# Attention over gathered rows: eight of a chunk's thirteen pairs of tiles weighted by ScalarE instead of VectorE

## The chip, the cores and the metric

One core of a Trainium2 chip runs the whole program. The metric is the device time of one execution in microseconds (us). Three executions of the kernel before took 2979.33 us in the median, 2975.68 to 2980.93.

## The reference

The program computes four graph layers over 3125 nodes of 128 features and E = 103125 edges, sorted by destination. The change lies in the last, a graph attention layer of H = 4 heads of C = 32 channels:

```python
xl = (x @ W_lin.T).reshape(N, H, C)
alpha = leaky_relu((xl[dst]*att_src).sum(-1) + (xl[src]*att_dst).sum(-1) + (ef*att_edge).sum(-1), 0.2)
amax = segment_max(alpha, dst)
e = exp(alpha - amax[dst])
alpha = e / (segment_sum(e, dst)[dst] + 1e-16)
out = segment_sum(xl[src] * alpha[..., None], dst)
```

So for each edge the source's row of 128 numbers is fetched, each head's 32 channels are multiplied by that head's exponential, and the results are added up by destination.

## The kernel before

Edges are taken in tiles of P = 128, one edge to a partition. K = 26 tiles make a chunk, and there are IT = 31 chunks. Two tiles make a pair, so a chunk has PAIRS = 13 of them, numbered 0 to 12. In the attention layer five engines work on successive chunks, each engine through its own list in a fixed order, held together by semaphores.

- **POOL** (`gather_rows`, gathers on L586) issues 26 indirect DMAs per chunk. Each fetches 128 rows of `tab3` (128 features and 4 scores) into one tile of `xg3[s]`; there are two such buffers, used in turn (s = 0, 1). A chunk's gathers are cut into six parts (`RELEASE`). Ahead of each part POOL waits until the pairs of the chunk two back, which lie in the same place, have been weighted (`s_xw`).
- **ACT** (`weights`), for chunk i: copies links between tiles (L756), waits until all gathers of chunk i have landed (`s_xg[s]`), copies the indices of chunk i + 2 (`next_indices`, L724), copies for chunk i + 2 the table blocks that PE picks target scores from, in two halves of 13 small copies (`copy_targets`, L751, each half with its block numbers loaded into registers and a wait for PE's pick before last), then waits for the exponents (`s_dif`) and writes the exponentials `e_two[:, s]` (L764).
- **DVE** (`chunk`) has per pair a `tile_pair`: two one-hot tiles of 128x256 (L1243) and then one product of the pair's gathered rows and exponentials, 128x256, into `xw3` (L1334). Between the pairs of chunk i stand the steps that make the exponents of chunk n = i + 1: one-hots for picking target scores (L1225), `take_half` (L1230), `add_scores` (L1265, which waits for all gathers of chunk n), running maxima (L1272 to L1306), exponents (L1311 to L1318). Pairs 0 to 2 of chunk n are done at the end of chunk i (`first_pairs`, after the factor of L1341).
- **PE** (`chunk`) adds each tile into PSUM with a matmul of the one-hot tile by the weighted rows (L1721) and one by the exponentials (L1722). Ahead of pairs 2 and 3 it picks a half of chunk i + 2's target scores (L1673), ahead of pair 4 it transposes the next chunk's scores (L1685), which need that chunk's gathers, and ahead of pairs 5, 6, 7 and 11 it does further small steps of that chain (L1690 to L1710).

The xw3 buffer holds one chunk; a pair of chunk i may be written once PE has used the same pair of chunk i - 1.

Of the kernel before, what the change touches and what calls it, by code (L numbers as in the profile page):

```python
# [26 lines left out]
ACT = mybir.ActivationFunctionType  # L27
# [8 lines left out]
H, C = 4, 32  # L36
ED = 16
R = 8
NB = 26
NPAD = NB * P  # L40
K = 26
IT = 31
T = K * IT
HK = K // 2
# [34 lines left out]
PAIRS = K // 2  # L79
SLOT = K + 2  # L80
LEAD = 3
RELEASE = ((0, 4), (4, 8), (8, 12), (12, 16), (16, 20), (20, 26))


def mm(n):

    return n * T
# [19 lines left out]
def build(nc, x, src, dst, ea, et, w0, b0, wrel, wself, bself, wlin, wedge, attsrc, attdst, attedge,  # L107
          bias, gamma, beta, out):
    ctx = ExitStack()
    with ctx:  # L110
# [3 lines left out]
        def sem(name):  # L114
            return ctx.enter_context(nc.semaphore(name))
# [66 lines left out]
        below = arena[:, 4 * NPAD:5 * NPAD].rearrange("p (b d) -> p b d", d=D)  # L182
# [9 lines left out]
        xw3 = arena[:, 0:K * D].rearrange("p (k d) -> p k d", d=D)  # L192
        xg3 = [carve(K * ROW).rearrange("p (k w) -> p k w", w=ROW) for _ in range(2)]
# [6 lines left out]
        e_two = carve(2 * (H * K + H)).rearrange("p (s n) -> p s n", s=2)  # L200
# [30 lines left out]
        lfb = sb("lfb", [1, 2, T], BF)  # L231
# [84 lines left out]
        s_ea = [sem(f"edge_attr_loaded{k}") for k in range(2)]  # L316
        s_eau = sem("edge_attr_used")
        s_xw = sem("rows_weighted")
        s_tp = sem("block_turned")
        s_lt = sem("turned_copied")  # L320
        s_mo = sem("block_multiplied")
# [203 lines left out]
        @block.gpsimd  # L525
        def _(pool):
            pool.iota(io_p[:, :], [[0, 1]], base=0, channel_multiplier=1).then_inc(s_io, 1)
            pool.iota(io_w[:, :], [[1, 256]], base=0, channel_multiplier=0).then_inc(s_io, 1)
            pool.memset(ones[:, :], 1.0).then_inc(s_io, 1)
            pool.memset(zeros[:, :], 0.0).then_inc(s_io, 1)  # L530
            pool.memset(zero_w[:, :], 0.0).then_inc(s_io, 1)
            pool.iota(io_c[:, :], [[1, HI * W]], base=0, channel_multiplier=0).then_inc(s_io, 1)
            pool.memset(ones_b[:, :], 1.0).then_inc(s_io, 1)


            def gather(r, n, m, table, indices):

                with pool.Fori(0, IT) as i:
                    for half in range(2):

                        pool.wait_ge(r.mm, mm(n) + i * K + HK * (half + 1))
                        pool.sem_inc(s_held, 1)
                        pool.tensor_copy(idx_buf[:, half * HK:(half + 1) * HK],
                                         indices[:, bass.ds(i * K + half * HK, HK)]).then_inc(r.ix, 1)
                        pool.wait_ge(r.ix, 2 * IT * m + 2 * i + half + 1)
                        pool.sem_inc(s_held, 1)
                        for k in range(half * HK, (half + 1) * HK):
                            pool.indirect_dma_start(
                                out=xg[:, k, :], out_offset=None, in_=table,
                                in_offset=bass.IndirectOffsetOnAxis(ap=idx_buf[:, k:k + 1], axis=0)  # L550
                            ).then_inc(r.g[k // r.share], 16)

            fits = take_flag(pool)
            with pool.If(fits == 0):
                for n in range(2):
                    pool.wait_ge(s_tabs, 16 * (n + 1))
                    gather(slow, n + 1, n, tabs[n], idx)
            for k, t in enumerate(s_t2):
                pool.wait_ge(t, 16 * len(range(k, LIVE, STAGES)))

            def gather_relations(i, s):

                pool.wait_ge(s_ixr, i + 1)
                for half in range(2):
                    pool.wait_ge(main.mm, i * K + HK * (half + 1))
                    pool.sem_inc(s_held, 1)
                    for k in range(half * HK, (half + 1) * HK):
                        pool.indirect_dma_start(  # L568
                            out=xg[:, k, :], out_offset=None, in_=tab2,
                            in_offset=bass.IndirectOffsetOnAxis(ap=idx_two[:, s, k:k + 1], axis=0)  # L570
                        ).then_inc(main.g[k // main.share], 16)
            with pool.Fori(0, IT // 2) as j:
                for s in range(2):
                    gather_relations(2 * j + s, s)
            gather_relations(IT - 1, 0)

            pool.wait_ge(s_tabr, 16 * len(TABLE3))

            def gather_rows(i, s):

                pool.wait_ge(s_ixr, IT + i + 1)
                for part in RELEASE:
                    pool.wait_ge(s_xw, PAIRS * i + part[1] // 2)
                    pool.sem_inc(s_held, 1)
                    for k in range(*part):
                        pool.indirect_dma_start(  # L586
                            out=xg3[s][:, k, :], out_offset=None, in_=tab3,
                            in_offset=bass.IndirectOffsetOnAxis(ap=idx_two[:, s, k:k + 1], axis=0)
                        ).then_inc(s_xg[s], 16)
            with pool.Fori(0, IT // 2) as j:  # L590
                for s in range(2):
                    gather_rows(2 * j + s, s)
            gather_rows(IT - 1, 0)


        @block.scalar
        def _(act):
# [125 lines left out]
            def next_indices(i, s):  # L723
                act.activation(idx_two[:, s, :], idx[:, bass.ds(i * K, K)], ACT.Copy).then_inc(s_ixr, 1)  # L724
# [14 lines left out]

            sdst3_rows = sdst3[:, :, :, :].rearrange("p b n h -> p (b n h)")  # L740

            def copy_targets(t):

                for q in range(2):
                    blocks = nc.values_load_multi_w_load_instructions(
                        b0_row[0:1, bass.ds(t, 1), 0, q * HK:(q + 1) * HK].rearrange("p o k -> p (o k)"),
                        engines=(mybir.EngineType.Activation,), min_val=0, max_val=NB - 2,
                        skip_runtime_bounds_check_because="blocks are below NB - 1")[1]
                    act.wait_ge(s_qmm, 2 * t + q + 1)
                    for x, b in enumerate(blocks):  # L750
                        last = act.activation(picked[:, q * HK + x, :], sdst3_rows[:, bass.ds(b * (3 * H), 6 * H)], ACT.Copy)  # L751
                    last.then_inc(s_tg, 1)

            def weights(i, s, j, more=True):

                act.activation(brk2[:, :, :, 1:K + 1], lfb[:, :, bass.ds(i * K, K)].unsqueeze(2).broadcast_to([1, 2, H, K]),  # L756
                               ACT.Copy).then_inc(s_d0, 1)
                if more:
                    act.wait_ge(s_xg[s], 16 * K * (j + 1))
                    next_indices(i + 2, s)  # L760
                    copy_targets(i + 2)
                act.wait_ge(s_dif, 2 * i + 2)
                act.wait_ge(main.mm, mm(1) + K * i)
                act.activation(e_two[:, s, :], dif, ACT.Exp).then_inc(s_exp, 1)  # L764
            act.wait_ge(ready["level2"], 1)
            act.wait_ge(s_b0, 32)
            act.wait_ge(ready["score_tables"], 1)
            with act.Fori(0, IT // 2 - 1) as j:
                for s in range(2):
                    weights(2 * j + s, s, j)  # L770
            weights(IT - 3, 0, IT // 2 - 1)
            weights(IT - 2, 1, IT // 2 - 1, more=False)
            weights(IT - 1, 0, IT // 2, more=False)
            for k, g in enumerate(G4):
                group_std(4, G4, k)
                for b in range(g.start, g.stop):
# [7 lines left out]
        def _(dve):  # L784
# [55 lines left out]
            dve.sem_inc(s_of, 2)  # L840
            dve.sem_inc(s_qd, 1)
            dve.sem_inc(s_eau, 2)
            dve.sem_inc(s_xw, K)


            for n in range(3):
# [395 lines left out]
            def onehot(i, k):  # L1242
                dve.tensor_scalar(oh3[:, k, :], wide[:, :], rel[:, bass.ds(i * K + k, 1)], None,  # L1243
                                  ALU.is_equal).then_inc(main.oh, 1)
# [81 lines left out]
            def tile_pair(i, s, p):  # L1326

                dve.wait_ge(main.mm, mm(1) + K * i + 2 * p + 2)
                for k in (2 * p, 2 * p + 1):
                    if k > 0:  # L1330
                        onehot(i, k)
                two = slice(2 * p, 2 * p + 2)
                e = e_two[:, s, 0:RG].rearrange("p (h k) -> p k h", k=K)
                dve.tensor_tensor(xw3[:, two, :].rearrange("p k (h c) -> p k h c", c=C),  # L1334
                                  xg3[s][:, two, 0:D].rearrange("p k (h c) -> p k h c", c=C),
                                  e[:, two, :].unsqueeze(3).broadcast_to([P, 2, H, C]), ALU.mult).then_inc(s_xw, 1)
# [124 lines left out]
        def _(pe):  # L1461
# [250 lines left out]
            def chunk(i, s, chain=True, targets=True):  # L1712
# [11 lines left out]
                for k in range(K):  # L1724
# [17 lines left out]
                        regs = load_tiles(i, k)  # L1742
                    b, reaches = (r[k % 4] for r in regs)
                    if k % 2 == 0:
                        pe.wait_ge(s_xw, K + PAIRS * i + k // 2 + 1)
                    with pe.If(reaches > 0):
                        add(k, b, 1)
                    add(k, b, 0).then_inc(main.mm, 1)
# [43 lines left out]
```

## Time and profile before

| | us |
|---|---|
| median of three executions | 2979.33 |
| the profiled execution's own time | 2980.62 |
| its span, first to last instruction | 2978.8 |
| attention layer, first gather to last matmul, about | 1779 to 2936 |
| POOL busy over the span | 1643.3 |
| PE busy over the span | 2133.5 |
| DVE busy over the span | 1620.0 |
| ACT busy over the span | 534.8 |

The span runs from the first instruction to the last; the 1.8 us around it belong to the execution's time. Busy time of an engine is the sum of its instructions, overlaps counted once. "Idle before" is time in which the engine stood still ahead of an instruction, and behind the arrow stands what ended it; "issue" means that nothing in the profile ended it. An x2 or x13 behind a row means so many instructions merged into one row. The granted PE clock is in parts of full speed.

### The profile page before, as it was taken

The page shows a single profiled execution, that of the slowest core. Times are in us where ns is not written, and L with a number is a line of the kernel's source. Part 1 is how long each engine was busy: PE and PEld are TensorE (multiplying, and loading weights), DVE is VectorE, ACT ScalarE, POOL GpSimd, SP SyncE. Part 2 cuts the span into 40 slices and gives each one's busy share as a digit, 9 for nine tenths or more (in the row PEclk, how much of TensorE's full clock was granted, in tenths as well). Part 3 has the DMA queues.
Part 4 walks back from the last instruction along what each step waited for, and adds up shares of the span by engine and source line. Part 5 has one row for each costly group of instructions (what it writes and reads, how often), then busy time and mean ns, then how long its engine had stood idle before and what let it go on. Part 6 is the DMA issues. An engine that isn't in the chain of part 4 may idle for free.

```text
span 2978.8 us, 51816 instructions
## 1 busy us (share of the span) xinstructions
PE 2133.5 (72%) x13727; PEld 1824.7 (61%) x13728; DVE 1620.0 (54%) x4446; ACT 534.8 (18%) x1565; POOL 1643.3 (55%) x1623
## 2 busy tenths in 40 slices
PE   2999798976667666666766653777777777777774
PEld 1444487964556655556656643777777777677774
DVE  7999765655434434333433453555555555555556
ACT  3777833321000000000000011111111111111102
POOL 0000000003777777777777737777777777777760
PEclk7999799988676667676666665555555555555555
DMA  3000000016222222222222223222222222222210
GB/s 60 0 0 0 0 1 1 0 43 180 57 58 60 59 59 58 61 58 58 60 59 58 55 75 77 72 71 73 72 74 77 75 72 72 72 71 72 60 43 22
DMA packets 184795, 163.51 MB, mean 55 GB/s; under 512 B 136958, under 2 KB 151019, under 8 KB 184747
## 3 DMA queue, kind: packets, MB, share of 16 engines
q0 software_dynamic: 51584, 107.40, 15.1%
q1 hardware_dynamic: 133163, 55.53, 7.5%
q8 instruction: 24, 0.39, 0.1%
q14 instruction: 24, 0.20, 0.0%
HBM read 146.00 MB, written 16.82 MB: 55 GB/s over the span
## 4 chain that ended last, share of the span: by engine, by line
POOL 40%; PE 23%; issue 18%; DVE 7%; DMA 4%; PEld 3%; ACT 3%; SPq 0%; DVEq 0%; POOLq 0%; ACTq 0%; PEldq 0%
POOL arena L568 22%; POOL arena L586 17%; PE ps L1627 7%; PE ps L1721 6%; PEld ps L1563 3%; PE ps L1563 3%; DMA arena<-tab,idx_two 3%; PE ps L1722 2%; PE ps L1519 1%; PE ps L1602 1%; ACT arena L669 1%; DVE arena L1243 1%; DVE arena L791 1%; DVE arena L1334 1%; ACT arena L641 1%
## 5 line engine op out<-in xcount | busy, mean ns | idle before, releaser
L568 POOL DMA_INDIRECT arena<-tab,idx_two x806 | 775.7, 962 | 955.5 <-issue 949.4
L586 POOL DMA_INDIRECT arena<-tab,idx_two x806 | 865.8, 1074 | 291.0 <-issue 283.4
L1519 PE MATMUL ps<-arena 128*128 128x128 f32 x3224 | 682.3, 385 | 345.0 <-DMA arena<-tab,idx_two 243.6
L1519 PEld LDWEIGHTS ps<-arena 128*128 128x128 f32 x3224 | 603.5, 283 | 424.1 <-issue 424.1
L1721 PE MATMUL ps<-arena 128*128 128x128 f32 x1660 | 639.5, 489 | 96.0 <-DVE ps L1353 48.0
L942 DVE TENSOR_SCALAR arena<-wide,rel 128x256 f32<-128x256 f32 x806 | 252.6, 387 | 559.4 <-PE ps L1519 559.3
L1721 PEld LDWEIGHTS ps<-arena 128*128 128x128 f32 x1660 | 445.2, 328 | 112.3 <-issue 109.5
L1722 PEld LDWEIGHTS ps<-arena 128*128 128x128 f32 x1660 | 453.5, 333 | 0.0
L1722 PE MATMUL ps<-arena 128*128 128x4 f32 x1660 | 354.7, 284 | 0.0
L1627 PE MATMUL ps<-arena 128*128 128x350 bf16 x806 | 265.7, 479 | 20.3 <-ACTq L654 15.4
L1243 DVE TENSOR_SCALAR arena<-wide,rel 128x256 f32<-128x256 f32 x806 | 253.3, 351 | 2.8
L1563 PEld LDWEIGHTS ps<-arena 128*128 128x128 bf16 x3750 | 210.8, 98 | 6.7 <-issue 6.5
L1563 PE MATMUL ps<-arena 128*128 x3750 | 211.4, 220 | 4.9 <-DVEq L1033 4.9
L669 ACT ACTIVATE arena<-ps 128x350 f32 x403 | 197.5, 490 | 77.0 <-PE ps L1630 41.0
L956 DVE TENSOR_TENSOR arena<-Hn 128x1400 bf16<-128x1400 f16 (+1 forms) x217 | 181.0, 834 | 20.3 <-PE ps L1630 5.8
L712 ACT ACTIVATE idx_two<-hidx 128x26 int32 (+1 forms) x31 | 6.8, 224 | 957.1 <-PE ps L1519 957.1
L1334 DVE TENSOR_TENSOR arena<-arena 128x256 f32<-128x256 f32 x403 | 170.0, 422 | 0.0
L1685 PE MATMUL ps<-ident,arena 128*104 128x128 f32 x31 | 14.1, 454 | 204.8 <-DVE arena L1230 181.5
L1265 DVE TENSOR_TENSOR arena<-arena 128x104 f32<-128x104 f32 x31 | 10.6, 342 | 259.4 <-DMA arena<-tab,idx_two 259.4
L724 ACT ACTIVATE idx_two<-idx 128x26 int32 (+1 forms) x31 | 6.9, 224 | 766.3 <-DMA arena<-tab,idx_two 700.4
L1685 PEld LDWEIGHTS ps<-ident,arena 128*104 128x104 f32 x31 | 5.0, 163 | 207.5 <-DVE arena L1230 177.9
L1627 PEld LDWEIGHTS ps<-arena 128*128 128x128 bf16 x806 | 65.4, 118 | 101.6 <-ACT arena L669 45.2
(233 smaller groups left out, 1859.3 us busy)
## 6 DMA issues: line engine op xcount, KB each, us to landing
arena<-tab,idx_two POOLq DMA_INDIRECT x1612, 2.5
arena<-dst_lo_row SPq DMA_DIRECT2D x31, 832.0 KB
tab<-arena SPq DMA_DIRECT2D x25, 512.0 KB, 2.6
arena<-in_edge_attr_dram SPq DMA_DIRECT2D x30, 208.0 KB
arena<-in_dst_dram SPq DMA_DIRECT2D x4, 338.0 KB
out_dram<-X SPq DMA_DIRECT2D x2, 576.0 KB
tab<-arena SPq DMA_DIRECT2D x2, 528.0 KB, 3.8
WR<-in_L_gnn_W_rel_dram SPq DMA_DIRECT2D x1, 512.0 KB, 4.6
```

The costliest lines, as they stand in the source:

```text
L568: pool.indirect_dma_start(out=xg[:, k, :], out_offset=None, in_=tab2, in_offset=bass.IndirectOffsetOnAxis(ap=idx_two[:, s, k:k + 1], axis= ...
L586: pool.indirect_dma_start(out=xg3[s][:, k, :], out_offset=None, in_=tab3, in_offset=bass.IndirectOffsetOnAxis(ap=idx_two[:, s, k:k + 1], a ...
L669: act.activation(count[:, :, bass.ds(base, W)], ps[:, (p % 8) * BK:(p % 8) * BK + HI * W].rearrange("p (w b) -> p b w", b=HI), ACT.Copy).t ...
L942: dve.tensor_scalar(oh[:, k, :], wide[:, :], rel[:, bass.ds(i * K + k, 1)], None, ALU.is_equal).then_inc(r.oh, 1)
L956: dve.tensor_tensor(pair_oh[q], wide_pair[:, :, 0:n], code16[:, bass.ds(i * K + 4 * q, n)].unsqueeze(1).broadcast_to([P, HI * W, n]), ALU. ...
L1243: dve.tensor_scalar(oh3[:, k, :], wide[:, :], rel[:, bass.ds(i * K + k, 1)], None, ALU.is_equal).then_inc(main.oh, 1)
L1334: dve.tensor_tensor(xw3[:, two, :].rearrange("p k (h c) -> p k h c", c=C), xg3[s][:, two, 0:D].rearrange("p k (h c) -> p k h c", c=C), e[: ...
L1519: return pe.matmul(acc[:, bass.ds(b * P + w * P, P)], one, xg[:, k, :], start=False, stop=False, skip_group_check=True)
L1563: last = pe.matmul(acc[:, o:o + P], slabs[h][:, c:c + P], parts[:, m, bass.ds(row, P)], start=False, stop=False, skip_group_check=True)
L1627: pe.matmul(ps[:, bank:bank + HI * W], src_oh[k // 4][:, :, k % 4], pair_oh[k // 4][:, :, k % 4], start=(k % 2 == 0), stop=False)
L1721: pe.matmul(acc[:, bass.ds(b * P + w * P, P)], one, xw3[:, k, :], start=False, stop=False, skip_group_check=True)
L1722: return pe.matmul(ps[:, bass.ds(b * H + (LIVE * P + w * H), H)], one, e[:, k, :], start=False, stop=False, skip_group_check=True)
```

## The change

Pairs 3 to 10 (`BY_SCALAR`) are weighted by ACT, pairs 0, 1, 2, 11 and 12 (`BY_VECTOR`) still by DVE. DVE keeps the one-hots of all pairs. ACT's weighting of one pair is eight activations, one for each of two tiles and four heads, of 128x32 numbers each with the exponential as a scale per partition. ACT's list is rearranged: what it did for chunk n now holds the weighting of chunk n - 1, and the block copies for chunk n + 2 stand ahead of the wait for the gathers of chunk n. POOL waits at each of its six release points for two semaphores instead of one, and PE ahead of a pair of ACT's for the one-hots and for ACT.

```diff
+BY_SCALAR = (3, 4, 5, 6, 7, 8, 9, 10)
+BY_VECTOR = tuple(p for p in range(PAIRS) if p not in BY_SCALAR)
...
                 for part in RELEASE:
-                    pool.wait_ge(s_xw, PAIRS * i + part[1] // 2)
+                    pairs = part[1] // 2
+                    pool.wait_ge(s_xw, len(BY_VECTOR) * i + sum(p < pairs for p in BY_VECTOR))
+                    pool.wait_ge(s_xa, len(BY_SCALAR) * i + sum(p < pairs for p in BY_SCALAR))
                     pool.sem_inc(s_held, 1)
...
+            def weigh(i, s, j, p):
+
+                act.wait_ge(s_exp, i + 1)
+                act.wait_ge(s_xg[s], 16 * K * (j + 1))
+                act.wait_ge(main.mm, mm(1) + K * i + 2 * p + 2)
+                for k in (2 * p, 2 * p + 1):
+                    for h in range(H):
+                        c = slice(h * C, (h + 1) * C)
+                        last = act.activation(xw3[:, k, c], xg3[s][:, k, c], ACT.Copy, scale=e_two[:, s, h * K + k:h * K + k + 1])
+                last.then_inc(s_xa, 1)
+
+            def weights(n, s, j, more=True, weighing=None):
 
                 for q in range(2):
...
+                    if weighing is not None:
+                        weigh(*weighing, 3 + q)
+                    if more:
+                        copy_targets(n + 2, q)
+                if weighing is not None:
+                    weigh(*weighing, 5)
+                act.activation(brk2[:, :, :, 1:K + 1], lfb[:, :, bass.ds(n * K, K)].unsqueeze(2).broadcast_to([1, 2, H, K]),
                                ACT.Copy).then_inc(s_d0, 1)
                 if more:
                     act.wait_ge(s_xg[s], 16 * K * (j + 1))
-                    next_indices(i + 2, s)
-                    copy_targets(i + 2)
-                act.wait_ge(s_dif, 2 * i + 2)
-                act.wait_ge(main.mm, mm(1) + K * i)
+                    next_indices(n + 2, s)
+                if weighing is not None:
+                    for p in BY_SCALAR[3:]:
+                        weigh(*weighing, p)
+                act.wait_ge(s_dif, 2 * n + 2)
+                act.wait_ge(main.mm, mm(1) + K * n)
                 act.activation(e_two[:, s, :], dif, ACT.Exp).then_inc(s_exp, 1)
...
+            weights(0, 0, 0)
             with act.Fori(0, IT // 2 - 1) as j:
                 for s in range(2):
-                    weights(2 * j + s, s, j)
...
+                    weights(2 * j + s + 1, 1 - s, j + s, weighing=(2 * j + s, s, j))
...
+            for p in BY_SCALAR:
+                weigh(IT - 1, 0, IT // 2, p)
...
                 for k in (2 * p, 2 * p + 1):
                     if k > 0:
                         onehot(i, k)
+                if p in BY_SCALAR:
+                    return
...
                     if k % 2 == 0:
-                        pe.wait_ge(s_xw, K + PAIRS * i + k // 2 + 1)
+                        p = k // 2
+                        if p in BY_SCALAR:
+                            pe.wait_ge(main.oh, mm(1) + K * i + k + 2)
+                            pe.wait_ge(s_xa, len(BY_SCALAR) * (i + 2) + BY_SCALAR.index(p) + 1)
+                        else:
+                            pe.wait_ge(s_xw, len(BY_VECTOR) * (i + 2) + BY_VECTOR.index(p) + 1)
```

## Rows read from the trace of the kernel before

**Rows 1.** Windows: stretch, busy us (x count) per engine, clock, DMA
```profile
2317.00:2353.00 36.00, 27.01 (x146) 26.29 (x146) 19.98 (x66) 3.94 (x29) 27.88 (x27) 0.50 0.28 73
1779.00:2890.00 1111.00, 794.13 (x4306) 770.07 (x4306) 601.34 (x1967) 132.81 (x856) 865.31 (x806) 0.50 0.28 72
2890.00:2936.00 46.00, 41.04 (x190) 40.42 (x191) 22.64 (x81) 1.57 (x2) 0.52 (x1) 0.50 0.02 4
```

**Rows 2.** Page, part 5: busy, mean ns | idle before, releaser
```profile
L568 POOL DMA_INDIRECT arena<-tab,idx_two x806 | 775.7, 962 | 955.5 <-issue 949.4
...
L586 POOL DMA_INDIRECT arena<-tab,idx_two x806 | 865.8, 1074 | 291.0 <-issue 283.4
...
L1334 DVE TENSOR_TENSOR arena<-arena 128x256 f32<-128x256 f32 x403 | 170.0, 422 | 0.0
```

**Rows 3.** Timeline of POOL after 2317: start, us, engine, line, [idle before]
```profile
2319.94 1.70 POOL L586 DMA_INDIRECT arena<-tab,idx_two  x1 [0.30 <-issue]
...
2325.69 1.97 POOL L586 DMA_INDIRECT arena<-tab,idx_two  x1 [0.30 <-issue]
...
2330.77 1.59 POOL L586 DMA_INDIRECT arena<-tab,idx_two  x1 [0.30 <-issue]
...
2335.16 0.94 POOL L586 DMA_INDIRECT arena<-tab,idx_two  x1 [0.30 <-issue]
...
2340.17 1.20 POOL L586 DMA_INDIRECT arena<-tab,idx_two  x1 [0.30 <-issue]
```

**Rows 4.** Timeline of POOL: first and last row of two lengths
```profile
1887.69 1.69 POOL L586 DMA_INDIRECT arena<-tab,idx_two  x1 [0.30 <-issue]
...
2824.47 1.69 POOL L586 DMA_INDIRECT arena<-tab,idx_two  x1 [0.30 <-issue]
...
1857.70 1.97 POOL L586 DMA_INDIRECT arena<-tab,idx_two  x1 [0.30 <-issue]
...
2830.22 1.97 POOL L586 DMA_INDIRECT arena<-tab,idx_two  x1 [0.30 <-issue]
```

**Rows 5.** Timeline of DVE: weightings and one-hots beside those gathers
```profile
2319.90 0.58 DVE L1243 TENSOR_SCALAR arena<-wide,rel 128x256 f32<-128x256 f32 x2
...
2320.40 0.41 DVE L1334 TENSOR_TENSOR arena<-arena 128x256 f32<-128x256 f32 x1
...
2325.92 0.59 DVE L1243 TENSOR_SCALAR arena<-wide,rel 128x256 f32<-128x256 f32 x2
...
2326.42 0.42 DVE L1334 TENSOR_TENSOR arena<-arena 128x256 f32<-128x256 f32 x1
...
2335.51 0.42 DVE L1334 TENSOR_TENSOR arena<-arena 128x256 f32<-128x256 f32 x1
```

**Rows 6.** Timeline of DVE: scores of chunks 0, 14 and 30
```profile
1815.71 0.34 DVE L1265 TENSOR_TENSOR arena<-arena 128x104 f32<-128x104 f32 x1 [16.36 <-DMA arena<-tab,idx_two]
...
2317.57 0.34 DVE L1265 TENSOR_TENSOR arena<-arena 128x104 f32<-128x104 f32 x1 [8.52 <-DMA arena<-tab,idx_two]
...
2892.41 0.34 DVE L1265 TENSOR_TENSOR arena<-arena 128x104 f32<-128x104 f32 x1 [11.12 <-DMA arena<-tab,idx_two]
```

**Rows 7.** Waits, 2000 to 2800 us: total, times, longest
```profile
DVE arena L1265 <- DMA arena<-tab,idx_two: 168.9, 22, 8.6
...
PE ps L1685 <- DVE arena L1230: 131.0, 22, 6.8
```

**Rows 8.** Timeline of ACT: block copies, exponential, a later normalisation
```profile
2323.23 1.59 ACT L751 ACTIVATE picked<-sdst 128x24 bf16 x13 [2.80 <-issue]
...
2328.52 0.29 ACT L764 ACTIVATE arena<-arena 128x108 f32<-128x108 f32 x1 [3.69 <-DVE arena L1318]
...
2944.38 3.57 ACT L623 ACTIVATE arena<-arena,st 128x128 f32<-128x128 f32 x9 [0.59 <-DVEq L788]
```

**Rows 9.** Timeline of PE: factor of the chunk ahead, and picking a half
```profile
2333.99 0.58 PE L1709 MATMUL ps<-arena 1*128 1x4 f32 x2
...
2343.82 0.50 PE L1673 MATMUL ps<-picked,arena 128*128 128x24 bf16 x13
```

More of the change, by code:

```diff
@@ L318, in build @@
         s_xw = sem("rows_weighted")
+        s_xa = sem("rows_weighted_by_act")
         s_tp = sem("block_turned")
@@ L740, in _ @@
             sdst3_rows = sdst3[:, :, :, :].rearrange("p b n h -> p (b n h)")
-            def copy_targets(t):
-                for q in range(2):
[L745 to L752, printed above, removed]
@@ L754, in weights, with copy_targets @@
-            def weights(i, s, j, more=True):
-                act.activation(brk2[:, :, :, 1:K + 1], lfb[:, :, bass.ds(i * K, K)].unsqueeze(2).broadcast_to([1, 2, H, K]),
+            def copy_targets(t, q):
+                blocks = nc.values_load_multi_w_load_instructions(
+                    b0_row[0:1, bass.ds(t, 1), 0, q * HK:(q + 1) * HK].rearrange("p o k -> p (o k)"),
+                    engines=(mybir.EngineType.Activation,), min_val=0, max_val=NB - 2,
+                    skip_runtime_bounds_check_because="blocks are below NB - 1")[1]
+                act.wait_ge(s_qmm, 2 * t + q + 1)
+                for x, b in enumerate(blocks):
+                    last = act.activation(picked[:, q * HK + x, :], sdst3_rows[:, bass.ds(b * (3 * H), 6 * H)], ACT.Copy)
+                last.then_inc(s_tg, 1)
@@ L767, in _ @@
             act.wait_ge(ready["score_tables"], 1)
+            weights(0, 0, 0)
             with act.Fori(0, IT // 2 - 1) as j:
                 for s in range(2):
-                    weights(2 * j + s, s, j)
-            weights(IT - 3, 0, IT // 2 - 1)
-            weights(IT - 2, 1, IT // 2 - 1, more=False)
-            weights(IT - 1, 0, IT // 2, more=False)
+                    weights(2 * j + s + 1, 1 - s, j + s, weighing=(2 * j + s, s, j))
+            weights(IT - 2, 1, IT // 2 - 1, more=False, weighing=(IT - 3, 0, IT // 2 - 1))
+            weights(IT - 1, 0, IT // 2, more=False, weighing=(IT - 2, 1, IT // 2 - 1))
+            for p in BY_SCALAR:
+                weigh(IT - 1, 0, IT // 2, p)
             for k, g in enumerate(G4):
@@ L842, in _ @@
             dve.sem_inc(s_eau, 2)
-            dve.sem_inc(s_xw, K)
+            dve.sem_inc(s_xw, 2 * len(BY_VECTOR))
+            dve.sem_inc(s_xa, 2 * len(BY_SCALAR))
             for n in range(3):
```

## The prediction

> **What bounds the kernel now.** Read the windows first [rows 1]. Over the whole attention layer, 1111 us, POOL is busy 865 us with 806 instructions, PE 794, DVE 601 and ACT only 133. PE's clock is granted at 0.50, the 1.2 GHz level, in both the sample chunk and the layer. No engine is full by these sums, so the groups come next. POOL's gathers take 1.074 us each, and of the 291.0 us in which POOL stood still before them 283.4 were ended by nothing but its own issue [rows 2]: the timeline shows this as a steady 0.30 us ahead of each gather, also ahead of the first of a release part (2319.94 is a chunk's fifth, 2325.69 its ninth, 2340.17 its nineteenth) [rows 3]. 806 x (1.074 + 0.30) is 1108 us, the whole layer. So POOL issues gathers back to back, and its waits for weighted rows cost nothing. The other engines wait for it: DVE 7.7 us per chunk (168.9 / 22) for gathers to land, and PE 6.0 us per chunk (131.0 / 22) ahead of L1685, which hangs behind that landing [rows 7]. The layer's pace is that of the landings, chunk 0 at 1815.71 and chunk 30 at 2892.41: 1076.7 / 30 = 35.9 us a chunk [rows 6].
>
> Now the same gather's length. The undisturbed one takes 0.94 us [rows 3], so 26 x (0.94 + 0.30 + 0.01 of rounding) = 32.5 us would be a chunk's bare issue. The 3.4 us above it are gathers that take longer: 1.70, 1.97, 1.59, 1.20 us [rows 3]. Laid beside DVE's timeline they explain themselves [rows 3, 5]. The gather of 2325.69 ends at 2327.66. DVE ran two one-hots from 2325.92 and then the weighting L1334 until 2326.84, and 2326.84 + 0.82 is the gather's end. The gather of 2319.94 ends at 2321.64, and L1334 of the pair before ended at 2320.81: 0.83 again. So a gather that meets a DVE instruction early in its life stands still until DVE's run of instructions is over, and does its last 0.83 us then. It is no certainty: the gather at 2335.16 overlaps L1334 at 2335.51 and takes 0.94. Because every chunk's chain is started by the landing, which is POOL's own, the two engines repeat the same figure: 26 rows of 1.69 or 1.70 us and 25 rows of 1.97 or 1.98 us, over the chunks from first to last [rows 4].
>
> **The change, part by part.** *DVE's eight weightings removed.* 8 x 0.422 = 3.4 us of DVE per chunk [rows 2], 105 us in all. DVE waits for landings anyway, so this by itself is worth nothing. What counts is how much of the 3.4 us of stretched gathers goes with it. Of the 3.4 the rows show 0.75 (pair 7, the 1.70 us gather), 1.02 (pair 9, 1.97), 0.64 (pair 11, 1.59) and 0.25 (2340.17, at L1225); the last 0.7 are stretches of 0.3 or less. I replay the chunk with L1334 struck out of pairs 6 to 10. Pair 7: the one-hots end 0.3 us sooner and only they stand there; the gather that met them at their start meets their end, 0.1 instead of 0.75. From here POOL is 0.65 us earlier against PE's steps, which don't move. Pair 8: its one-hots can now be met, 0 to 0.6, take 0.3. Pair 9: POOL arrives during the scans or just behind the 0.6 us of one-hots, take 0.1 for 1.02. Pair 11 keeps its weighting, but the run ahead of it is 0.4 us shorter, take 0.5 for 0.64. Pairs 0 to 2, three runs of 1.0 us with their weighting still in, are met by gathers today without a stretch; with POOL's phase shifted one may be hit, take 0.3. The 0.25 and the small 0.7 stay. Sum 0.1 + 0.3 + 0.1 + 0.5 + 0.3 + 0.95 = 2.25 us against 3.4: 1.15, call it 1.2 us saved per chunk. Bounds: all stretches gone is 3.4, and all of them moved elsewhere is 0; if the phase falls badly it is below nothing, three stretches of 0.75 at pairs 0 to 2 against the 1.77 of pairs 7 and 9, that is -0.5. I take 1.2, the replay. Weighting and gathering overlap in some 29 chunks: 29 x 1.2 = 35 us.
>
> A rule bears on this. The Trainium skill (SBUF — State Buffer, on engine ports) says that VectorE and GpSimd share a port pair as an exclusive lock, which a VectorE instruction with two SBUF inputs takes only against a GpSimd instruction that reads SBUF. If gathers counted as writers only, L1334 could never stretch one and this part would be worth 0. The trace contradicts that reading: the stretch of 1.02 us goes on to the end of L1334, not of the one-hots [rows 3, 5].
>
> *ACT's weighting added.* 64 activations of 128x32 per chunk. No row shows one of this form. Thirteen copies of 128x24 without a scale take 1.59 us, 0.12 each; nine of 128x128 with scale and bias per partition take 3.57, 0.40 each [rows 8]. I take 0.21: its width is that of the first. That makes 8 x 0.21 + 0.1 = 1.8 us a pair, 14.4 a chunk (8.5 to 26 at the two ends), on an engine that is busy 3.9 of 36 us [rows 1]. The sum of it is harmless; its place matters. Count from a landing. The exponential comes at +10.9 [rows 6, 8], pair 3 is weighted by +13. PE picks the first half of the chunk after next at +26.3 [rows 6, 9], for which ACT must wait before it overwrites the copies. Then: copies 1.6, pair 4 1.8, registers for the next half 2.8 [rows 8], copies 1.6, pair 5 1.8, links 0.4: +36.3. The next landing is at +35.9 before, +34.7 after, so ACT is 1.6 us late at it. That costs nothing: PE needs 29.9 us for 13 pairs and all its small steps (35.9 less 6.0), 2.3 a pair, and is at pair 11 at +16.4 [rows 6, 9], hence at pair 6 not before +5 and at pair 10 not before +14. ACT has pair 6 at 1.6 + 0.2 + 1.8 = +3.6 and pair 10 at +10.8. The exponential moves from +10.9 to about +11.2, wanted by PE at +16.4. Without that cover ACT's lateness would add to each chunk one to one; 3.3 us more of it reach PE's need, and PE's waiting (6.0 less the 1.2 saved) takes up another 4.8.
>
> The Trainium skill (ScalarE: Activation LUTs, rules for kernel authors) speaks against this move: multiplications belong on VectorE, up to about three times faster in bf16. Here the trace would make it 1.7 us for 0.42 per pair, and the rule looks at the engine's time alone; it changes the sum only where ACT gates PE. By the page's 93 ns for each per-partition operand an activation would be about 0.12 + 0.093 + 0.007 = 0.22 us, an estimate.
>
> *POOL's second wait.* 6 x 31 = 186 more waits in POOL's queue, with the 26 gathers of a chunk behind them. A release part's wait and semaphore step lie today within the same 0.30 us as no wait at all [rows 3], so I take 0; the other end is one more 0.30 each, 56 us. Below nothing is excluded. Are they met? A part needs pairs of the chunk two back. Pairs 4 and 5, the tightest, are ready 2 us after the landing at the latest, and POOL comes to their release (the ninth gather, 2325.69) at +8.1; pairs 6 and 7 are ready by +5.4 and wanted behind +13.2 (2330.77, the twelfth gather) [rows 3].
>
> *PE's additional waits*, 8 a chunk, between 0 and 0.3 us each, lie in its 6.0 us. *Block copies ahead of the landing*: their semaphore is wanted by PE a chunk later, so they gain and cost 0. The indices for POOL come up to 2 us later, 30 us ahead of their use. *Tail*: from the last landing to the last matmul PE is busy 41 of 46 us [rows 1], and ACT at 1.8 us a pair starts its pairs at +11 while PE is still in the chunk before: unchanged within 1 us. *Head*: chunk 0 has no weighting beside its gathers, 0.
>
> **Sum.** 2980.6 - 35 = 2945.6 for an execution like the profiled one, which lies 1.3 us above the median of the runs; against the median 2944.
>
> **Rivals.** *Nearly all stretches go.* With 3.4 us less in DVE's list the figure may settle on a phase without hits, 2.0 to 3.4 us a chunk: 58 to 99 us, 2921 down to 2880, middle 2905. For it: at pairs 0 to 2 the gathers already pass between DVE's instructions. Against: 13 runs of one-hots and five weightings remain to be met.
>
> *The stretches only move*, a saving between -0.5 and 0.6 us: 2962 to 2994, middle 2972. For it: two engines locked in phase; three whole runs of 1.0 us at pairs 0 to 2 are free of hits today. Against: less time on DVE in all, 5 weightings in place of 13.
>
> *The second wait shows* (slower): each of 186 waits adds its own time to POOL's queue, in the one engine without slack. At 0.30 it is 56 - 35 = 21 us over the time before, 3000. It turns the sign from 0.19 us each. Against: the same 0.30 with and without a wait now.
>
> *ACT gates PE* (slower): if one activation takes 0.40 us, a pair is 3.3, ACT is ready at 26.3 + 1.6 + 3.3 + 2.8 + 1.6 + 3.3 + 0.4 = +39.3, and pair 10 is weighted 16.7 us behind that, at 56.0 less the period P after the next landing. PE wants it at +14.1 and has P - 29.9 to wait, so P = (56.0 - 14.1 + 29.9) / 2 = 35.9: the gain is gone, and from here it turns slower. At 0.5 a pair is 4.1, P = 38.7, and 29 x 2.8 = 81 us are lost, 3060. Against: the small copies' 0.12.
>
> **How the numbers follow.** Forecast case (0.6 to 2.0 us a chunk, 2922 to 2962) 0.60; nearly all go 0.13; only move 0.16; second wait 0.07; ACT gates 0.04. What a measurement can tell from no change is 0.2%, 6 us. Faster: 0.60 + 0.13 + 0.08 of the moving case = 0.81; within 6 us: 0.05 of the moving case and 0.02 of the second wait, 0.07; slower 0.12. The range 2912 to 2980 leaves out half of the second case, the upper end of the third and most of the last two, about 0.2.
>
> **What would show it.** Right: L586 mean near 1.03 instead of 1.074, its idle still 0.30 and issue-ended; the rows of 1.97 gone; landings 34.7 us apart; ACT's activations 0.2 us apart; L1685's wait for PE near 5 us. Wrong: waits of POOL on ACT or 0.4 us ahead of parts; PE waiting for ACT at L1721; rows of 1.7 or more at pairs 0 to 2 or 11.

## The result, and the profile after

The changed kernel took 2906.19 us in the median of 4 runs (2902.14 to 2909.0), the kernel before 2977.51 beside it. The ratio is 0.9765, with a 95% interval of 0.975 to 0.978: 70 us faster, where 35 were forecast. The time lies 6 us below the range. With 2.4 us saved per chunk the outcome is that of the rival "nearly all stretches go" (2.0 to 3.4 us a chunk, middle 2905).

First the page of the changed kernel, part 5: busy us and mean ns of one | idle us before them. L591 is the gathers (before L586), L766 ACT's weighting, L1270 the one-hots (before L1243).

```profile
L591 POOL DMA_INDIRECT arena<-tab,idx_two x806 | 793.3, 984 | 290.8 <-issue 274.7
...
L766 ACT ACTIVATE arena<-arena 128x32 f32<-128x32 f32 x1984 | 431.7, 305 | 5.5 <-PE ps L1751 3.3
...
L1270 DVE TENSOR_SCALAR arena<-wide,rel 128x256 f32<-128x256 f32 x806 | 250.6, 351 | 1.5
```

The gathers are 72.5 us shorter in all (865.8 to 793.3) [rows 2], 0.984 us each for 1.074. POOL's idle time is what it was, 291 us, ended by issue. That one group is the whole result: the span fell by 71.8 us, 2978.8 to 2907.0. Outside the gathers nothing moved: the first landing is 1.1 us later, and from the last landing to the end of the span it is 86.5 us (86.4 before). Next DVE's timeline with the scores of chunks 0, 15 and 30, each right behind its landing.

```profile
1816.82 0.34 DVE L1292 TENSOR_TENSOR arena<-arena 128x104 f32<-128x104 f32 x1 [16.25 <-DMA arena<-tab,idx_two]
...
2318.80 0.34 DVE L1292 TENSOR_TENSOR arena<-arena 128x104 f32<-128x104 f32 x1 [5.07 <-DMA arena<-tab,idx_two]
...
2820.53 0.34 DVE L1292 TENSOR_TENSOR arena<-arena 128x104 f32<-128x104 f32 x1 [11.47 <-DMA arena<-tab,idx_two]
```

1003.7 / 30 = 33.5 us a chunk, against 35.9 [rows 6]. The bare issue is 32.5, so 1.0 us of stretches is left of 3.4. The chunk that begins at 2318.80 shows what is left, in POOL's timeline and beside it in DVE's (L1363 is DVE's weighting, before L1334).

```profile
2321.17 1.09 POOL L591 DMA_INDIRECT arena<-tab,idx_two  x1 [0.30 <-issue]
...
2327.56 0.94 POOL L591 DMA_INDIRECT arena<-tab,idx_two  x1 [0.30 <-issue]
...
2331.31 1.28 POOL L591 DMA_INDIRECT arena<-tab,idx_two  x1 [0.30 <-issue]
...
2340.39 1.09 POOL L591 DMA_INDIRECT arena<-tab,idx_two  x1 [0.30 <-issue]
...
2320.86 0.59 DVE L1270 TENSOR_SCALAR arena<-wide,rel 128x256 f32<-128x256 f32 x2
...
2327.06 0.59 DVE L1270 TENSOR_SCALAR arena<-wide,rel 128x256 f32<-128x256 f32 x2
...
2330.76 0.67 DVE L1270 TENSOR_SCALAR arena<-wide,rel 128x256 f32<-128x256 f32 x2
...
2331.36 0.41 DVE L1363 TENSOR_TENSOR arena<-arena 128x256 f32<-128x256 f32 x1
...
2331.70 0.60 DVE L1270 TENSOR_SCALAR arena<-wide,rel 128x256 f32<-128x256 f32 x2
...
2332.22 0.41 DVE L1363 TENSOR_TENSOR arena<-arena 128x256 f32<-128x256 f32 x1
```

The long gather at pair 9 [rows 3] is gone: in its place one of 0.94 us, issued when the one-hots of 2327.06 were nearly over. One stretch of 0.34 us is left, at pair 11: the gather of 2331.31 ends at 2332.59, which is 0.82 us behind the end of L1363 at 2331.77. It does not wait for the end of VectorE's run: pair 12's one-hots (2331.70) and product (2332.22, until 2332.63) follow without a gap. Short stretches of 0.15 us stand at pair 7's one-hots (the gather of 2321.17, the one-hots of 2320.86) and near the rescaling of the sums ahead of L1252, the former L1225 (2340.39). In the whole layer the rows of 1.28 and 1.29 us (24 of them) are now the commonest long ones; rows of 1.69 to 1.70 and of 1.97 to 1.98 us [rows 4] do not occur at all. ACT's timeline of the same chunk:

```profile
2320.90 0.21 ACT L729 ACTIVATE idx_two<-idx 128x26 int32 x1
...
2321.02 8.57 ACT L766 ACTIVATE arena<-arena 128x32 f32<-128x32 f32 x40
...
2329.95 0.29 ACT L788 ACTIVATE arena<-arena 128x108 f32<-128x108 f32 x1 [0.37 <-DVE arena L1345]
...
2345.34 1.57 ACT L755 ACTIVATE picked<-sdst 128x24 bf16 x13 [13.18 <-PE ps L1702]
```

The waits between 2000 and 2750 us, 22 to 23 chunks (in total, times, longest; L1338 is the first step of the exponents, the former L1311):

```profile
ACT picked L755 <- PE ps L1702: 312.0, 23, 14.3
...
DVE arena L1292 <- DMA arena<-tab,idx_two: 116.0, 22, 6.6
...
PE ps L1714 <- DVE arena L1257: 71.3, 22, 4.7
...
DVE arena L1338 <- PE ps L1732: 26.5, 22, 2.0
...
PE ps L1750 <- ACT arena L766: 26.2, 29, 1.1
```

ACT comes to the index copy 2.1 us behind the landing (2318.80), weights pairs 6 to 10 in one run of 40 activations in 8.57 us, and has the exponential at +11.2. Before its copies it waits 13.6 us a chunk (312.0 / 23) for PE's pick. PE waits for ACT's rows 1.1 us a chunk (26.2 / 23) and still has 3.2 us (71.3 / 22) ahead of L1714.

### The profile page after: what moved, and what is told of

Same layout as the page of the kernel before. It is cut to its first block, busy times and chain, and to the rows that moved or that the text cites. A ratio compares the mean times of both kernels' runs of the same rounds, so it can differ in the third digit from the quotient of the medians.

```text
span 2907.0 us, 54374 instructions
## 1 busy us (share of the span) xinstructions
PE 2139.3 (74%) x13722; PEld 1829.0 (63%) x13728; DVE 1547.5 (53%) x4198; ACT 936.4 (32%) x3536; POOL 1570.1 (54%) x1623
## 4 chain that ended last, share of the span: by engine, by line
POOL 35%; PE 25%; issue 17%; DVE 7%; ACT 6%; DMA 4%; PEld 4%; SPq 0%; DVEq 0%; ACTq 0%; POOLq 0%; PEldq 0%
POOL arena L571 23%; POOL arena L591 12%; PE ps L1656 7%; PE ps L1750 7%; PE ps L1592 4%; PEld ps L1592 4%; DMA arena<-tab,idx_two 3%; ACT arena L766 3%; PE ps L1751 2%; PE ps L1548 2%; PE ps L1631 1%; ACT arena L674 1%; DVE arena L1270 1%; DVE arena L817 1%; DVE arena L1363 1%
## 5 line engine op out<-in xcount | busy, mean ns | idle before, releaser
L571 POOL DMA_INDIRECT arena<-tab,idx_two x806 | 775.1, 962 | 957.1 <-issue 950.1
L591 POOL DMA_INDIRECT arena<-tab,idx_two x806 | 793.3, 984 | 290.8 <-issue 274.7
L766 ACT ACTIVATE arena<-arena 128x32 f32<-128x32 f32 x1984 | 431.7, 305 | 5.5 <-PE ps L1751 3.3
L1270 DVE TENSOR_SCALAR arena<-wide,rel 128x256 f32<-128x256 f32 x806 | 250.6, 351 | 1.5
L755 ACT ACTIVATE picked<-sdst 128x24 bf16 x754 | 90.9, 207 | 439.1 <-PE ps L1702 397.4
L640 ACT ACTIVATE arena<-arena 128x1536 bf16 x50 | 74.2, 1483 | 137.0 <-PE ps L1592 135.6
L1714 PE MATMUL ps<-ident,arena 128*104 128x128 f32 x31 | 14.1, 454 | 124.5 <-DVE arena L1257 101.8
```

Source lines behind the costliest of these rows:

```text
L571: pool.indirect_dma_start(out=xg[:, k, :], out_offset=None, in_=tab2, in_offset=bass.IndirectOffsetOnAxis(ap=idx_two[:, s, k:k + 1], axis= ...
L591: pool.indirect_dma_start(out=xg3[s][:, k, :], out_offset=None, in_=tab3, in_offset=bass.IndirectOffsetOnAxis(ap=idx_two[:, s, k:k + 1], a ...
L766: last = act.activation(xw3[:, k, c], xg3[s][:, k, c], ACT.Copy, scale=e_two[:, s, h * K + k:h * K + k + 1])
```

## The experiments

The theory at the start: time leaves with the gathers' stretches, and a gather is stretched when it meets a run of VectorE instructions (several in a row without a gap) near its own start. The rivals: part of the gain comes from the new place of the block copies; or it goes in proportion to the VectorE time removed, whichever pair it is; or who writes the rows matters. All ratios are to the kernel before on the same chip.

**The order without the weighting (copies_alone).** No pair goes to ACT and POOL has one wait per release point again; ACT's list keeps the new order.

```diff
-BY_SCALAR = (3, 4, 5, 6, 7, 8, 9, 10)
+BY_SCALAR = ()
```

> The changed kernel's order with no pair given to ACT: DVE weights all 13, ACT only makes its block copies ahead of the wait for the gathers. Theory (the gain is gathers no longer stretched by VectorE's weightings): 2977 within 8 us, gathers at 1.07 us in the mean, landings 35.9 us apart. Rival (the new place of the block copies brings part of the gain): 2905 to 2960.

Measured: 2978.88 us, ratio 0.9998 (0.9988 to 1.0007). The page's row of the gathers:

```profile
L590 POOL DMA_INDIRECT arena<-tab,idx_two x806 | 865.5, 1074 | 290.2 <-issue 282.3
```

Mean 1.074 us, as before. With the weighting on DVE the new place of the copies is worth nothing.

**The same products done by VectorE as well (shadow_eight_b).**

```diff
+SHADOW = (3, 4, 5, 6, 7, 8, 9, 10)
...
                 if p in BY_SCALAR:
+                    if p in SHADOW:
+                        x = SHADOW.index(p)
+                        dve.wait_ge(s_xd, len(SHADOW) * i + x + 1)
+                        dve.tensor_tensor(shadow[:, :].rearrange("p (k h c) -> p k h c", h=H, c=C),
+                                          wide[:, :].rearrange("p (k h c) -> p k h c", h=H, c=C),
+                                          head[:, :].unsqueeze(1).unsqueeze(3).broadcast_to([P, 2, H, C]), ALU.mult).then_inc(s_xd, 1)
                     return
```

> The changed kernel, and VectorE besides does a product of the same shape for each of pairs 3 to 10, from two constant SBUF tiles into a tile nobody reads; each waits for the one before it, done long ago. ACT still does the real weighting. Theory (VectorE's occupation of what gathers need is what cost): back to 2977 within 10 us, gathers at 1.07 us in the mean. Rival (who writes the rows, and when they come, matters): stays at 2906.

Measured: 2985.14 us, ratio 1.0005 (0.9995 to 1.0015). The whole gain is gone, though ACT still writes the rows and VectorE's products go nowhere. From the list of groups, the gathers, ACT's weighting and the idle products:

```profile
L594 POOL DMA_INDIRECT arena<-tab,idx_two x806 | 865.7, 1074 | 291.1 <-issue 280.7 <-DVE arena L1373 6.7 <-ACT arena L769 3.7
...
L769 ACT ACTIVATE arena<-arena 128x32 f32<-128x32 f32 x1984 | 432.1, 306 | 5.5 <-PE ps L1761 3.3 <-ACT arena L791 0.6
...
L1367 DVE TENSOR_TENSOR shadow<-wide,head 128x256 f32<-128x256 f32 x248 | 104.1, 420 | 0.0
```

Mean 1.074 us again, and the same row lengths are back: 25 rows of 1.69 or 1.70 us and 25 of 1.97 or 1.98. So it is VectorE's occupation by these products that lengthened the gathers, and moving the work to ACT costs nothing by itself. The idle products do two things at once: they can be met by a gather, and they push back what follows in VectorE's list. This run does not tell the two apart; before_delayed does the second alone.

**Which pairs (pairs_7_9, pairs_others).** The same code with another tuple: (7, 9), and (3, 4, 5, 6, 8, 10).

> Only pairs 7 and 9 weighted by ACT, the two whose weighting ended the 1.7 and 1.97 us gathers. Theory: 0.65 and 0.9 us a chunk go, 29 x 1.55 = 45 us, 2932 (2920 to 2945). Rival (the gain goes with the VectorE time removed, whichever pair it is): two of eight, 18 us, 2960.

> Pairs 3, 4, 5, 6, 8 and 10 by ACT, 7 and 9 left to VectorE. Theory: the two long stretches stay, the rest of the changed kernel's gain, 71 - 45 = 26 us, comes: 2951 (2940 to 2970). Rival (by VectorE time removed): six of eight, 53 us, 2924.

Measured: 2961.13 us for pairs 7 and 9, ratio 0.9937 (0.992 to 0.9953), 19 us; 2953.89 for the others, ratio 0.9915 (0.9899 to 0.9932), 25 us. For pairs 7 and 9 I had expected 45 us by their own stretches, which missed; for the others 26, and 25 came. That agreement is luck: the 26 was the whole gain less the 45 that missed. By VectorE time removed it is the other way round, 18 fits the first and 53 misses the second, so neither rule holds for both; and the two parts make 44 us of the 70 that they bring together. What each edit does is not a sum of its pairs. The timelines of pairs_7_9, first POOL, then DVE (L1363 a weighting, L1270 one-hots, L1351 another comparison):

```profile
2324.26 2.74 POOL L591 DMA_INDIRECT arena<-tab,idx_two  x1 [0.30 <-issue]
...
2323.92 0.33 DVE L1270 TENSOR_SCALAR arena<-wide,rel 128x256 f32<-128x256 f32 x1
...
2324.18 0.27 DVE L1351 TENSOR_SCALAR base_row<-wide,rel 1x128 f32<-1x128 f32 x1
...
2324.38 0.60 DVE L1270 TENSOR_SCALAR arena<-wide,rel 128x256 f32<-128x256 f32 x2
...
2324.90 0.41 DVE L1363 TENSOR_TENSOR arena<-arena 128x256 f32<-128x256 f32 x1
...
2325.24 0.60 DVE L1270 TENSOR_SCALAR arena<-wide,rel 128x256 f32<-128x256 f32 x2
...
2325.76 0.41 DVE L1363 TENSOR_TENSOR arena<-arena 128x256 f32<-128x256 f32 x1
```

The 1.97 us gathers are gone, as expected, but POOL now arrives earlier, and in 14 chunks of 31 a gather meets VectorE just ahead of pair 11: it stands until 2326.17, the end of pair 12's L1363, and takes 2.74 us. The kernel before has one row of that length; removing a stretch moved the next gathers onto a longer run. (The counts are those of the profiled execution, 2969.10 us, the longest of the four; the others took 2959 to 2962.) In pairs_others POOL keeps the rows of 1.97 to 1.99 us (in 19 chunks), and gets 1.42 us rows (in 29) that were not there.

**Phase alone (before_delayed).** Nothing is taken off VectorE; three tiny sums (`DELAY = 3`), one waiting for another, stand ahead of pair 7 in the kernel before.

```diff
+                for r in range(DELAY):
+                    dve.wait_ge(s_xd, DELAY * i + r + 1)
+                    dve.tensor_tensor(tiny[0:1, :], head[0:1, :], head[0:1, :], ALU.add).then_inc(s_xd, 1)
                 tile_pair(i, s, 7)
```

> The kernel before with nothing taken from VectorE: three tiny sums of 4 numbers, one waiting for the other, stand ahead of pair 7 and push its run some 0.4 us back. Theory of phase (a gather is stretched when it meets a run, and the run's place against POOL decides): the 1.70 us gather at pair 7 passes ahead of the run and goes to 0.95; by itself 0.75 x 29 = 22 us less, 2956, with stretches behind it moved either way, 2935 to 2980, and the row lengths another set than 1.70 and 1.97. Rival (the gain goes with VectorE time removed): a little VectorE time added, 2978 to 2990, the same row lengths.

Measured: 2951.73 us, ratio 0.989 (0.9873 to 0.9906): 32 us faster with more work on VectorE. Its timelines of DVE and POOL:

```profile
2309.68 0.50 DVE L1382 TENSOR_TENSOR tiny<-head 1x4 f32<-1x4 f32 x3
...
2310.23 0.62 DVE L1247 TENSOR_SCALAR arena<-wide,rel 128x256 f32<-128x256 f32 x2
...
2310.77 0.47 DVE L1338 TENSOR_TENSOR arena<-arena 128x256 f32<-128x256 f32 x1
...
2309.53 0.95 POOL L589 DMA_INDIRECT arena<-tab,idx_two  x1 [0.30 <-issue]
...
2310.78 0.94 POOL L589 DMA_INDIRECT arena<-tab,idx_two  x1 [0.30 <-issue]
...
2315.83 1.64 POOL L589 DMA_INDIRECT arena<-tab,idx_two  x1 [0.30 <-issue]
```

The run of pair 7 begins at 2310.23. Behind the landings it begins at 2.88 us in the median of the chunks, 0.55 us later than the 2.33 of the kernel before, while the exponents (9.81 for 9.80) and pair 11 (12.17 for 12.18) stay in place. The gather of 2309.53 is already in its last 0.83 us and is not touched; the next, of 2310.78, comes in at the run's end and takes 0.94 us, and here it is L1338 (DVE's weighting in this file) that takes 0.47 us instead of 0.41. The 1.70 us rows are gone from the layer, those of 1.97 but for one, and the place at pair 9 is taken by 1.64 (12 rows) and 1.41 or 1.42 (11). So where a run lies against the gathers, its phase, is a cause in its own right.

**More of POOL's waits (more_pool_waits).**

```diff
                     pool.wait_ge(s_xa, len(BY_SCALAR) * i + sum(p < pairs for p in BY_SCALAR))
+                    for _ in range(4):
+                        pool.wait_ge(s_xw, len(BY_VECTOR) * i + sum(p < pairs for p in BY_VECTOR))
```

> The changed kernel with four more waits on an already reached semaphore at each of POOL's six release points, 744 in all. If a wait costs POOL nothing that is not hidden in the 0.30 us between gathers: 2906 within 6 us. If the change's 186 added waits cost time, four times as much is added here: 0.05 us each would make 37 us, 2943, and the gap at the release points would show it.

Measured: 2914.94 us, ratio 0.9771 (0.9755 to 0.9788), against 0.9765 for the changed kernel. (The kernel before took 2983.34 us on this chip.) Four times as many added waits as the change brought show no difference; the gap between two gathers is 0.30 or 0.31 us everywhere in this trace.

**The copies behind the landing (copies_behind).**

```diff
                 for q in range(2):
...
-                    if more:
-                        copy_targets(n + 2, q)
...
                     next_indices(n + 2, s)
+                    for q in range(2):
+                        copy_targets(n + 2, q)
```

> The changed kernel with the block copies back behind the wait for the next gathers, ahead of pair 6. ACT then has pair 6 some 9 us behind the landing instead of 3.6, and pair 10 at +16; PE at pair 6 at about +7.6 waits 1.5 us more, which its 3 to 4 us of waiting ahead of L1714 absorbs. So POOL still sets the pace: within 12 us of the changed kernel (ratio to before 0.975 to 0.981), PE's wait at L1714 shrinking. If the place of the copies is what keeps ACT off the path, landings are more than 34.0 us apart and the ratio is above 0.985.

Measured: 2942.49 us, ratio 0.9868 (0.9852 to 0.9885), where the changed kernel has 0.9765: 31 us of the gain are lost, and my forecast missed. Its waits between 2000 and 2750 us; below them one of the 21 gathers of 2.53 or 2.54 us, with the DVE run beside it.

```profile
PE ps L1714 <- DVE arena L1257: 61.1, 21, 4.0
...
PE ps L1750 <- ACT arena L766: 42.7, 20, 2.2
...
DVE arena L1338 <- PE ps L1732: 57.7, 22, 3.5
```

The timelines, POOL's gather and DVE's run:

```profile
2282.91 2.53 POOL L591 DMA_INDIRECT arena<-tab,idx_two  x1 [0.30 <-issue]
...
2282.84 0.60 DVE L1270 TENSOR_SCALAR arena<-wide,rel 128x256 f32<-128x256 f32 x2
...
2283.36 0.40 DVE L1363 TENSOR_TENSOR arena<-arena 128x256 f32<-128x256 f32 x1
...
2283.69 0.60 DVE L1270 TENSOR_SCALAR arena<-wide,rel 128x256 f32<-128x256 f32 x2
...
2284.22 0.40 DVE L1363 TENSOR_TENSOR arena<-arena 128x256 f32<-128x256 f32 x1
```

PE's slack ahead of L1714 shrank little, to 2.9 us a chunk (61.1 / 21), so neither ACT nor PE became the bound: POOL stood still before its gathers for 291.6 us, as ever, 284.3 of it ended by issue. Its gathers did lengthen, to 1.033 us, 832.3 us in all. The signs that I had named for ACT on the path (landings over 34.0 us apart, a ratio above 0.985) both came, 34.7 and 0.9868, without that cause: they could not tell it from longer gathers. What moved is the chain: PE waits 2.1 us at a time for ACT's rows (42.7 / 20), so DVE's L1338 waits 1.4 us a chunk longer than in the changed kernel (57.7 / 22 against 26.5 / 22) and comes 11.5 us behind the landing instead of 10.0. The run of pairs 11 and 12 starts later against POOL, and a gather meets it at its beginning: 2284.62, its end, + 0.82 is the end of the gather of 2282.91. So the reordering, worth nothing alone, is worth 31 us beside the weighting, by where the later chain falls against the gathers and not because anything waits for ACT in the end.

**How far it goes (after_delayed_7, after_delayed_11, pairs_3_to_12, pairs_all).** Two delays of the same kind as above in the changed kernel, ahead of pair 7 and of pair 11 (the runs begin 0.55 and 0.7 us later behind the landing); and more pairs given to ACT, pairs 0 to 2 right behind the exponential.

> The changed kernel with three tiny sums of 4 numbers ahead of pair 7's one-hots. Theory of phase: the changed kernel lies on a lucky phase with 31 us of stretches; with less VectorE time in each run even another phase has few, so 0 to 1 us a chunk more: ratio to before 0.976 to 0.985. If VectorE time alone counted (three tiny sums are nothing): 0.9765.

> The changed kernel with the tiny sums ahead of pair 11 instead, whose run (L1270 twice, L1363) stretches one gather to 1.28 us. Pushed back 0.4 us the run meets that gather at its start or lets it pass: either 0.34 us a chunk less, ratio 0.973, or up to 1 us more, 0.985.

> Pairs 11 and 12 by ACT too, ahead of the exponential. In the changed kernel the largest stretch left is 0.34 us at pair 11 (gathers of 1.28). Theory: that goes, 10 us, 2896, unless the moved phase finds a new run: 2890 to 2925. ACT is then done with pair 12 some 3.7 us later, at +14.5 behind a landing, still ahead of PE's +16.4. Rival (ACT gates PE): PE waits for ACT at the tiles and the time rises above 2915.

> All 13 pairs by ACT, pairs 0 to 2 right behind the exponential, so that VectorE weights nothing. With pairs 3 to 12 by ACT the stretches left were 16 gathers of 1.81 us met by the runs of pairs 0 to 2, 14 us of 33. Theory: these go, POOL's mean length is 0.96 to 0.97 us, ratio 0.968 to 0.974. Rival (ACT, with 13 x 1.75 = 22.8 us of weighting a chunk and two late waits for picks, now gates PE): PE waits for ACT, landings above 33.5 us apart, ratio above 0.98.

| kernel | median us | ratio to before | 95% interval | gathers, busy us |
|---|---|---|---|---|
| changed kernel | 2906.19 | 0.9765 | 0.975 to 0.978 | 793.3 |
| delay ahead of pair 7 | 2908.82 | 0.9758 | 0.9742 to 0.9775 | 793.1 |
| delay ahead of pair 11 | 2896.52 | 0.9723 | 0.9707 to 0.974 | 781.4 |
| pairs 3 to 12 | 2914.01 | 0.977 | 0.9754 to 0.9787 | 794.6 |
| pairs 0 to 12 | 2903.26 | 0.9744 | 0.9728 to 0.976 | 791.3 |

The last column is the profiled execution's; for pairs 3 to 12 that was the shortest of the four, 2906.05 us. Giving ACT pairs 11 and 12 brought nothing: the 1.28 us rows went, and there were nineteen of 1.80 or 1.81 us, where the changed kernel has five; they meet the run of pair 2 (one-hots, product, and the product of the target scores, L1264, behind it). Giving it all 13 removed these, and rows of 1.43 us (12) and of 1.21 to 1.24 (26) came; I had forecast a mean of 0.96 to 0.97 us and a ratio of 0.968 to 0.974, and it was 0.982 and 0.9744. ACT did not gate PE in either: PE's wait ahead of its score transposes, which hang on POOL's landing, stayed above 3 us a chunk (69.6 / 22 and 75.0 / 23). The cheapest version is the best: the delay ahead of pair 11 takes the 1.28 us rows away, and what stays regular is the 0.15 us at pair 7. Page row of its gathers:

```profile
L594 POOL DMA_INDIRECT arena<-tab,idx_two x806 | 781.4, 969 | 290.5 <-issue 280.4
```

0.969 us each. With 0.945 us for an undisturbed gather (the rows of 0.94 and 0.95), 781.4 - 806 x 0.945 = 20 us of stretches are left over the layer, against 32 in the changed kernel. It beats both kernels, and needed three instructions a chunk on VectorE that compute nothing. The same delay ahead of pair 7, where only short stretches were left, changed nothing (0.9758 for 0.9765).

## Why the prediction was wrong, step by step

- *The bound* was right: POOL's own issue before and after, 291 us of idle time ended by issue in both [rows 2].
- *A met gather ends 0.83 us behind VectorE's run*: right that VectorE's work holds it, only in part right on until when. The shadow products show the first as cause and not as coincidence. The second holds for the long rows (2326.17 + 0.83, 2284.62 + 0.82). But all 24 rows of 1.28 or 1.29 us in the changed kernel end 0.82 or 0.83 us behind pair 11's product, while pair 12's one-hots and product follow without a gap; by the rule the gather of 2331.31 would have stood until 2332.63 and taken 2.15 us. The nineteen rows of 1.80 or 1.81 us of pairs_3_to_12 end 0.76 us behind L1264. What lets a gather in between two instructions of a run stays open. The Trainium skill (SBUF — State Buffer, on engine ports) tells of a lock between VectorE and GpSimd, held for a whole instruction, and this agrees in kind. In these traces a gather stands through six instructions in a row (2.74 us), and the reading by which a gather counts as no reader of SBUF, worth 0, is contradicted by the 24 rows above, which wait for the end of a product.
- *The step that failed* is the replay of one chunk, "Sum 0.1 + 0.3 + 0.1 + 0.5 + 0.3 + 0.95 = 2.25 us against 3.4". The trace after has 1.0. Taking each gather's length above 0.945 us and sorting it by the VectorE instruction whose end lies about 0.83 us ahead of the gather's, per chunk (us over the layer / 31):

| stretches at | before | forecast | measured |
|---|---|---|---|
| pair 7 | 0.71 | 0.1 | 0.12 |
| pair 8 | 0.00 | 0.3 | 0.01 |
| pair 9 | 0.88 | 0.1 | 0.08 |
| pairs 11 and 12 | 0.74 | 0.5 | 0.36 |
| pairs 0 to 2 | 0.25 | 0.3 | 0.24 |
| all other places | 0.77 | 0.95 | 0.21 |
| sum | 3.36 | 2.25 | 1.02 |

The terms for pairs 7 and 9 came nearly as given. The term that failed most is the last, "The 0.25 and the small 0.7 stay": 0.95 was given and 0.2 is left, which is 0.74 of the 1.23 us by which the gain was missed. 24 of these rows stood at the single one-hot ahead of pair 11 (1.24 us each), an instruction that the change did not touch; they went because the gathers came to it at another time. Pair 8's 0.3 did not come, and pairs 11 and 12 kept less than given. The replay moved POOL once, behind pair 7, and held the small stretches fixed. They are no fixed terms: pairs_7_9 and pairs_others show that each stretch removed moves the later gathers against DVE's chain. The separate gains, 19 and 25 us, don't add up to 70. Which way the phase would fall the replay could not tell.
- *Readings of the rows before*: these were off, without weight in the sum. The 1.59 us gather ended with pair 12's product, not pair 11's. Pairs 0 to 2 were already met before, with seven rows of 1.80 or 1.81 us. And the gathers of 2319.94, 2325.69, 2330.77 and 2340.17 are a chunk's fourth, eighth, eleventh and eighteenth, so none begins a release part; the true first ones (2321.94, 2327.97) have the same 0.30 us ahead of them. The middle of 2962 to 2994 is 2978 and not 2972.
- *The signs of being wrong*: two of those named came, in small: PE waits for ACT 1.1 us a chunk, and five rows of 1.81 us stand at pairs 0 to 2.
- *The range* took 0.13 for the outcome that came and so ended at 2912. before_delayed shows how wide it should have been: a shift of 0.55 us alone moves this kernel by 32 us.
- *ACT's price* was right: 431.7 / 1984 = 0.218 us an activation for 0.21. By the Trainium skill (ScalarE: Activation LUTs, under What ACT_TABLE_LOAD costs) a per-partition operand adds about 93 ns; the estimate of 0.22 us from it agrees with the 0.218. Pair 10 was due at +10.8 behind the landing and was weighted at +10.8, the exponential at +11.2 as forecast, the index copy at +2.1 for +1.6.
- *POOL's second wait at 0* was right, and more_pool_waits shows it.
- *The copies' new place at 0* was half right: 0 by itself, but 31 us with the weighting. I had argued only whether ACT would be late beyond PE's slack, which it wasn't, and not that its lateness shifts DVE's chain.
- *PE's waits* at L1714 were forecast near 5 us and are 3.2. The period fell by 2.4 us instead of 1.2, which takes the 6.0 to 3.6, and PE now also waits 1.1 us a chunk for ACT.
- *Head and tail at 0*: right within 1.2 us.

## What to carry to other kernels

Where one engine issues back to back and another can stretch its instructions, look for sets of equal long rows that return every period: they are a resonance, and each has a start, a run of instructions that it met, and a length that follows from the end of an instruction in that run, often the last. Forecast a change to such a loop as a new draw of the phase, bounded by the bare issue below and not as the old stretches less those removed. And before work is moved, try a delay of some 0.5 us at the run that is met: here it gave 32 us where the change gave 70, and ahead of pair 11 a further 0.4% on top of the change, while ahead of pair 7 in the changed kernel it gave nothing.

## What the runs showed of the hardware that I had not expected

- A gather that meets a run of VectorE instructions can stand through six of them, products and one-hots together: 2.74 us instead of 0.94. The instructions of the run follow each other without a gap. In the rows of 2.74 and 2.53 us it doesn't get in between; in those of 1.28 us it does, behind one product.
- One-hots alone, comparisons with one tensor input, stretch gathers as well. In the timelines of pairs_all, where VectorE weights nothing, a gather that begins during two one-hots ends 0.82 us behind them, at 2183.77:

```profile
2182.36 0.59 DVE L1270 TENSOR_SCALAR arena<-wide,rel 128x256 f32<-128x256 f32 x2
...
2182.55 1.22 POOL L590 DMA_INDIRECT arena<-tab,idx_two  x1 [0.30 <-issue]
```

- It works the other way too, though less: a product met by a gather takes 0.47 us instead of 0.41 (before_delayed, 2310.77).
- Adding 248 products of 0.42 us to VectorE, which in the changed kernel waits a sixth of its time for POOL (116.0 / 22 = 5.3 us of 33.5), cost 72 us of program time (2985.14 against 0.9765 of the same chip's 2983.34, 2913), two thirds of their own 104 us.
